# Node features prepared during the index stage, in-degrees carried by the edge sums, and the flag in the count stage's tail

## What was changed

During the index stage, all features are loaded by ScalarE's queue into memory that `AT` takes later, split into `parts` by ScalarE and GpSimd, and turned by TensorE; the load of each index list is cut into 96 partitions and 1. In the count stage the ring of edge attributes has a column of ones beside it, so the sums' column 128 is the in-degree; ScalarE, not GpSimd, issues the store of the sums, and the flag is computed behind the last window. The start stage loads all edge sums at once, takes `inv` and `ind` from their last column and keeps each as one row in memory; later stages read that row broadcast to 128 partitions.

```diff
-def phase_index(nc, d, src, dst):
+def phase_index(nc, d, x, src, dst):
...
+        flat = d["AT"][:].rearrange("p k n -> p (k n)").bitcast(F32)
+        xall, xrest = (flat[:, j * KB * D:(j + 1) * KB * D].rearrange("p (k f) -> p k f", f=D) for j in range(2))
+        xts = flat[:, 2 * KB * D:2 * KB * D + ROWS]
+        pieces = ((0, 8), (8, 16), (16, 24), (24, 25))
+        groups = [(g, min(g + 4, KB)) for g in range(0, KB, 4)]
...
+        even = full // 16 * 16
         @block.sync
...
-                sp.dma_start(ids[0:full, n, :], ap[0:full * 512].rearrange("(q e) -> q e", e=512)).then_inc(loaded, 16)
+                sp.dma_start(ids[0:even, n, :], ap[0:even * 512].rearrange("(q e) -> q e", e=512)).then_inc(loaded, 16)
+                sp.dma_start(ids[even:full, n, :], ap[even * 512:full * 512].rearrange("(q e) -> q e", e=512)).then_inc(loaded, 16)
...
+            for i, (a, b) in enumerate(pieces):
+                last = min(len(groups), (b + 3) // 4)
+                sp.wait_ge(x_moved, last)
+                sp.dma_start(d["xT"][:, a * P:b * P], xts[:, a * P:b * P]).then_inc(x_out, 16)
+            sp.wait_ge(x_out, 16 * len(pieces))
+        def low_part(pool, i):
+            a, b = pieces[i]
+            pool.wait_ge(x_mid, i + 1)
+            nc.gpsimd.tensor_tensor(parts[:, a:b, 2, :], xrest[:, a:b, :], parts[:, a:b, 1, :], ALU.subtract).then_inc(x_lo, 1)
         @block.gpsimd
...
+            for i, (a, b) in enumerate(pieces):
+                pool.wait_ge(x_hi, i + 1)
+                nc.gpsimd.tensor_tensor(xrest[:, a:b, :], xall[:, a:b, :], parts[:, a:b, 0, :], ALU.subtract).then_inc(x_rest, 1)
+                if i:
+                    low_part(pool, i - 1)
+            low_part(pool, len(pieces) - 1)
+        @block.scalar
...
+            def moved(g):
+                a, b = groups[g]
+                act.wait_ge(x_turned, g + 1)
+                nc.scalar.copy(xts[:, a * P:b * P], d["agg"][:, g % 2, 0:(b - a) * P]).then_inc(x_moved, 1)
+            def middle(i):
+                a, b = pieces[i]
+                act.wait_ge(x_rest, i + 1)
+                nc.scalar.copy(parts[:, a:b, 1, :], xrest[:, a:b, :]).then_inc(x_mid, 1)
+            for i, (a, b) in enumerate(pieces):
+                act.wait_ge(*piece_in(i))
+                nc.scalar.copy(parts[:, a:b, 0, :], xall[:, a:b, :]).then_inc(x_hi, 1)
+                for g in range(len(groups)):
+                    if group_piece(g) == i:
+                        moved(g)
+                middle(i)
         @block.tensor
...
+            for g in range(2):
+                turn(g)
             pe.wait_ge(floats, 1)
...
             nc.tensor.matmul(row_ps[:], ones[:], spread[:], start=True, stop=True).then_inc(row, 1)
+            for g in range(2, len(groups)):
+                turn(g)
             pe.wait_ge(done, 1)
 def phase_build(nc, d, edge_attr):
...
-        ring = m.sb("ring", [P, SRING, GT, D])
+        ring = m.sb("ring", [P, SRING, GT, D + 1])
...
+        vector, tensor, sync = to_flag(nc, m, d, "flag", most, MOST_EXACT, seg_ps[0][0:1, 0:P])
         @block.gpsimd
...
+            nc.gpsimd.memset(ring[:, :, :, D:D + 1], 1.0).then_inc(consts, 1)
...
-                    pool.dma_start(d["se"][bass.ds(w * WIN, WIN), :], seg[:, u, :]).then_inc(stored[u], 16)
         @block.vector
...
+            dve.wait_ge(emptied, NWIN + 2)
+            vector(dve, nc.vector.tensor_reduce(most[:], d["bound"][:], AX.X, ALU.max))
         @block.tensor
...
-                    ins = nc.tensor.matmul(seg_ps[u][:, 0:D], hot_d[:, j, :], attr, start=opens and j == 0, stop=True, skip_group_check=True)
+                    ins = nc.tensor.matmul(seg_ps[u][:, 0:D + 1], hot_d[:, j, :], attr, start=opens and j == 0, stop=True, skip_group_check=True)
         @block.scalar
...
+                act.wait_ge(emptied, w + 3)
+                waited(act, past_act)
+                act.dma_start(d["se"][bass.ds(w * WIN, WIN), :], seg[:, u, :]).then_inc(stored[u], 16)
-def phase_flag(nc, d):
...
-def phase_start(nc, d, x, repeats):
+def phase_start(nc, d, repeats):
...
         @block.sync
+            for c in range(NC):
+                sp.dma_start(se[:, chunk(c), :], rows_of(d["se"], c)).then_inc(s_in[c], 16)
...
+            for j, name in enumerate(("inv", "ind")):
+                sp.dma_start(d[name].rearrange("a (b p) -> (a b) p", p=SN), rows[j * NB:(j + 1) * NB, :]).then_inc(r_out, 16)
+            for c in range(NC):
+                sp.wait_ge(moved, c + 1)
+                sp.dma_start(d["meT"][:, c * CH:(c + 1) * CH], mean_e[:, c % 2, :]).then_inc(e_out[c % 2], 16)
...
         @block.vector
+            for c in range(NC):
+                dve.wait_ge(s_in[c], 16)
+            degree = se[:, :, D]
+            nc.vector.tensor_scalar(least[:], degree, 1.0, None, ALU.max).then_inc(v, 1)
...
+            for c in range(NC):
+                nc.vector.tensor_tensor(se[:, chunk(c), 0:D], se[:, chunk(c), 0:D],
+                                        scale[:, 0, chunk(c)].unsqueeze(2).to_broadcast([SN, SUB, D]), ALU.mult).then_inc(mean, 1)
             dve.wait_ge(dest_r, 1)
             repeats.block(dve, rep, rep_past, 0, 0)
...
-                for k in range(KB):
-                    ins = nc.tensor.matmul(in_degrees(c), ones[:], d["AT"][:, k, bass.ds(c * CH, CH)],
-                                           start=(k == 0), stop=(k == KB - 1), skip_group_check=True)
...
-                sp.dma_start(inv[:], d["inv"][:, cols]).then_inc(q["i_in"], 16)
+                sp.dma_start(inv[:], d["inv"][:, cols].to_broadcast([P, CH])).then_inc(q["i_in"], 16)
...
-        dram("inv", [P, ROWS])
-        dram("ind", [P, ROWS])
-        dram("se", [NPAD, D])
+        dram("inv", [1, NPAD])
+        dram("ind", [1, NPAD])
+        dram("se", [NPAD, D + 1])
```

More of the change, by code:

```diff
@@ L97, in phase_index, with piece_in, group_piece @@
             "padded", "loaded", "consts", "v", "floats", "bounds", "tp", "row", "done", "turned"))
+        flat = d["AT"][:].rearrange("p k n -> p (k n)").bitcast(F32)
+        xall, xrest = (flat[:, j * KB * D:(j + 1) * KB * D].rearrange("p (k f) -> p k f", f=D) for j in range(2))
+        xts = flat[:, 2 * KB * D:2 * KB * D + ROWS]
+        parts = d["parts"]
+        pieces = ((0, 8), (8, 16), (16, 24), (24, 25))
+        real = N - (KB - 1) * P
+        x_in = [m.sem(f"x_in{i}") for i in range(len(pieces))]
+        x_zero, x_hi, x_rest, x_mid, x_lo, x_turned, x_moved, x_out = (m.sem(n) for n in (
+            "x_zero", "x_hi", "x_rest", "x_mid", "x_lo", "x_turned", "x_moved", "x_out"))
+        groups = [(g, min(g + 4, KB)) for g in range(0, KB, 4)]
+        def piece_in(i):
+            return x_in[i], 16
+        def group_piece(g):
+            return next(i for i, (a, b) in enumerate(pieces) if a <= groups[g][0] < b)
         block = ctx.enter_context(nc.Block())
         full = NQ - 1
+        even = full // 16 * 16
         @block.sync
@@ L112, in _ @@
             nc.gpsimd.memset(ids[:, 1, :], PADW).then_inc(padded, 1)
+            nc.gpsimd.memset(xall[:, KB - 1, :], 0.0).then_inc(x_zero, 1)
             nc.gpsimd.iota(first[:], [[-2, NQ], [-1, 2]], base=NG, channel_multiplier=0,
@@ L119, in _ @@
             nc.gpsimd.memset(ones[:], 1.0).then_inc(consts, 1)
+            for i, (a, b) in enumerate(pieces):
[5 more added lines that the diff above has]
+        @block.scalar
+        def _(act):
+            for i, (a, b) in enumerate(pieces[:-1]):
+                act.dma_start(xall[:, a:b, :], x[a * P:b * P, :].rearrange("(k p) f -> p k f", p=P)).then_inc(x_in[i], 16)
+            act.wait_ge(x_zero, 1)
+            act.dma_start(xall[0:real, KB - 1, :], x[(KB - 1) * P:N, :]).then_inc(x_in[-1], 16)
+            def moved(g):
[13 more added lines that the diff above has]
+                middle(i)
         @block.vector
@@ L128, in step @@
                 dve.wait_ge(v, steps[0])
-            dve.wait_ge(loaded, 96)
+            dve.wait_ge(loaded, 128)
             nc.vector.tensor_scalar(part[:, 1, :], ids[:, 1, :], 5, None, ALU.logical_shift_right)
@@ L182, in _, with turn @@
         def _(pe):
+            def turn(g):
+                a, b = groups[g]
+                pe.wait_ge(*piece_in(group_piece(g)))
+                if g >= 2:
+                    pe.wait_ge(x_moved, g - 1)
+                for k in range(a, b):
+                    ins = nc.tensor.transpose(d["agg"][:, g % 2, (k - a) * P:(k - a + 1) * P], xall[:, k, :], d["ident"][:])
+                ins.then_inc(x_turned, 1)
+            for g in range(2):
+                turn(g)
             pe.wait_ge(floats, 1)
@@ L266, in phase_build @@
         hot_d = m.sb("hot_d", [P, GT, WIN])
-        ring = m.sb("ring", [P, SRING, GT, D])
-        seg = m.sb("seg", [WIN, 2, D])
+        ring = m.sb("ring", [P, SRING, GT, D + 1])
+        seg = m.sb("seg", [WIN, 2, D + 1])
+        most = m.sb("most", [P, 1])
         cnt_ps = [m.ps(f"cnt_ps{i}", [P, 2, 512]) for i in range(2)]
```

(163 more changed lines are left out.)

## What the kernel has to compute

```python
# first network (SAGE), twice:
s    = segment_sum(x[src], dst);  deg = segment_sum(ones, dst)
out  = (s / maximum(deg, 1)) @ W_l + x @ W_r + b
# second network: attention with the 8 best edges of each source node
# third network (GRU over messages), twice:
act_e = concatenate([h[dst], h[src], e]) @ Wm.T + bm
a     = segment_sum(act_e, dst) / maximum(deg, 1)       # so the mean of e over in-edges is needed
h     = gru_cell(a, h, Wih, Whh, bih, bhh)
# fourth network: two sums over the edges, then h @ W + b
# x = layernorm(x + network(x)) after each of the four
```

## The kernel as it stood

| | us |
|---|---|
| median of 3 runs | 2666.78 |
| the profiled execution's own time | 2666.3 |
| its span in the profile | 2664.4 |
| TensorE busy | 2091.0 |
| VectorE busy | 1748.7 |
| GpSimd busy | 842.0 |
| ScalarE busy | 829.5 |

### Its profile

The page is one execution under the profiler, slowest core; times in us unless marked ns, Lnnn a source line. Parts: engine busy times, 40 slices in busy tenths (PEclk is TensorE's granted clock), DMA queues, the critical chain, the costliest instruction groups (busy, mean ns, idle before and its releaser), DMA issues. The chain is left out here.

```text
span 2664.4 us, 39514 instructions
## 1 busy us (share of the span) xinstructions
PE 2091.0 (78%) x8265; PEld 833.0 (31%) x8266; DVE 1748.7 (66%) x3558; ACT 829.5 (31%) x1572; POOL 842.0 (32%) x944
## 2 busy tenths in 40 slices
PE   4988887747887986787787777777873797998998
PEld 1333333323443651121121111111211354544454
DVE  4877777746786556998898898988984242332112
ACT  0123334431010114555555555555551121221000
POOL 1001111110000003777777777777777000000000
PEclk9999999988898995555555555556555898998999
DMA  1222222214112220111111111111111333221110
GB/s 41 81 77 77 74 77 73 73 35 133 55 57 82 64 54 12 16 20 17 19 17 20 20 16 20 18 18 20 17 19 19 113 107 89 58 71 56 57 32 24
DMA packets 204782, 129.58 MB, mean 49 GB/s; under 512 B 34200, under 2 KB 203898, under 8 KB 204744
## 3 DMA queue, kind: packets, MB, share of 16 engines
q1 hardware_dynamic: 176008, 114.32, 14.6%
q0 software_dynamic: 28736, 14.77, 4.0%
HBM read 95.68 MB, written 33.32 MB: 48 GB/s over the span
## 5 line engine op out<-in xcount | busy, mean ns | idle before, releaser
L1374 POOL DMA_INDIRECT g_parts<-heads,at_rowno x800 | 767.8, 960 | 284.6 <-issue 255.7
L817 PE MATMUL g_agg<-g_AT,g_parts 128*128 (+1 forms) x2625 | 525.7, 361 | 45.3 <-PEq L882 36.1
L1421 PE MATMUL at_s_ps<-at_none,at_identb 128*128 128x448 bf16 x700 | 372.0, 531 | 239.4 <-ACT g_parts L1460 138.7
L1422 PE MATMUL at_s_ps<-at_ajp,at_pick 12*128 12x448 bf16 x700 | 369.7, 528 | 0.0
L817 PEld LDWEIGHTS g_agg<-g_AT,g_parts 128*128 128x128 bf16 x2625 | 259.8, 100 | 302.0 <-PEq L882 37.9
L367 PE MATMUL bd_cnt_ps<-bd_hot_hd,bd_hot_lo 128*128 128x512 bf16 x586 | 226.1, 390 | 97.8 <-DVE bd_hot_hd L342 79.7
L342 DVE TENSOR_SCALAR bd_hot_hd<-bd_codes,bd_shifts,gi_places 128x800 bf16<-128x800 int16 x586 | 282.4, 482 | 0.0
L341 DVE TENSOR_SCALAR bd_hot_lo<-bd_low,gi_lows 128x128 bf16<-128x128 int16 x586 | 147.9, 252 | 143.7 <-issue 104.4
L1460 ACT COPY at_S<-at_s_ps 128x448 f32<-128x448 f32 x350 | 181.8, 533 | 164.0 <-PE at_s_ps L1422 112.4
L1421 PEld LDWEIGHTS at_s_ps<-at_none,at_identb 128*128 128x128 bf16 x700 | 73.4, 105 | 487.0 <-ACT g_parts L1460 238.3
L1460 ACT COPY g_parts<-at_s_ps 128x448 f32<-128x448 f32 x350 | 181.0, 531 | 129.7 <-PE at_s_ps L1422 122.2
(11 more groups left out here) (345 smaller groups left out, 2183.0 us busy)
## 6 DMA issues: line engine op xcount, KB each, us to landing
bd_ring<-in_edge_attr SPq DMA_DIRECT2D x293, 128.0 KB, 2.1
g_parts<-heads,at_rowno POOLq DMA_INDIRECT x800, 2.4
g_parts<-ptab SPq DMA_DIRECT2D x12, 672.0 KB, 5.8
ptab<-g_stage SPq DMA_DIRECT2D x14, 336.0 KB, 2.9
c_inv<-inv SPq DMA_DIRECT2D x14, 224.0 KB, 2.6
c_xT<-xT SPq DMA_DIRECT2D x14, 224.0 KB, 2.7
g_meT<-meT SPq DMA_DIRECT2D x14, 224.0 KB, 2.5
g_ind<-ind SPq DMA_DIRECT2D x14, 224.0 KB, 2.6
```

Of the source, the lines that this page charges most:

```text
L817: ins = nc.tensor.matmul(out, d["parts"][:, k, part, :], d["AT"][:, k, bass.ds(c * CH, CH)], start=(k == 0 and part == 0), stop=(k == KB - ...
L1374: nc.gpsimd.indirect_dma_start(G[:, k, :], None, heads, bass.IndirectOffsetOnAxis(ap=rowno[:, k:k + 1], axis=0)).then_inc(q[f"gath{half}"] ...
L1421: nc.tensor.matmul(s_ps[n % SIDES][:, 0:CH], identb[:], none[:, cols], start=True, stop=False)
L1422: nc.tensor.matmul(s_ps[n % SIDES][:, 0:CH], pick[:, h, :], ajp[:, cols], start=False, stop=True).then_inc(q["smm"], 1)
```

## Measured

Faster: a run takes 2.6% less time than it did.

The changed kernel takes 2597.65 us (median of 4 runs, 2596.88 to 2598.40) against 2665.86 us for the kernel before in the same comparison: 68.2 us less, a ratio of 0.9743 with a 95% interval of 0.9732 to 0.9755. The profiled execution has a span of 2595.0 us, against 2664.4 us before.

A forecast was written before the change was run, and what follows sets the result against it. Where the change acts, three short stages, each closed by a barrier, were taken to bound the kernel one after the other. Index, count matrix, flag and start terms gave 2666.8 + 0 + 1 - 5 - 46 = 2617 us, range 2603 to 2633.

The forecast's parts named there:

- 46 us off this stage: Start stage: the feature split and seven degree rounds leave, 78.6 us becomes about 32 us, so minus 46 us.
- the load of all edge sums: Start stage: loading 1.6 MB of edge sums takes about 14 us, up to 18 for shorter rows.
- 4 us for start and scales: Start stage: 4 us allowed for start and scales within the about 32 us that stay.
- The scaling of the sums: Start stage: scaling seven chunks on VectorE at about 0.6 us each takes 4.3 us.
- the repeat block: Start stage: one repeat block of four pairs of passes, 1.86 us per pair over 784, stays at 7.8 us.
- dropping the separate stage that computes the flag: End of count stage: the flag's few steps run while the last sums are stored, minus 5 us.
- the prediction's line for the count stage: Count matrix: 129 columns for 128 in two small products and a store moved to ScalarE, plus 1 us.
- the indices 8 to 10 us earlier: Index stage: splitting the 97-partition load into 96 and 1 brings indices some 8 to 10 us earlier.
- a feature chain that might end after VectorE: Index stage: a new ScalarE and GpSimd chain may end after VectorE; stage put at no change, give or take 6 us.
- The prediction's way to be slower: Later stages: 42 loads of `inv` and `ind` each 2 us longer, 84 us, kernel about 2701 us; slower 0.02.

## Afterwards

### Why the prediction missed, point by point

**The main cause.** Half of the gain is that the start stage no longer has seven rounds of degree products, reciprocals and stores. With these rounds put back alone, the start stage took 57.6 us instead of 23.1, and the kernel 2631.3 us instead of 2597.65. In their place the in-degree is column 128 of edge sums that are computed anyway: one 129th column made the count stage no longer (540.0 us before and after), and the reciprocal is one operation of 0.33 us over 112 x 28 instead of seven of 2.94 us. Stage by stage, from the traces, in us: rounds -34.5, features out of the start stage -21.0, features into the index stage +14.5, index lists' loads split -14.7, GpSimd relieved of the stores of edge sums -8.1, no separate flag stage -3.4. The two figures for the features are differences between stages; no run moves the features alone. The sum is -67.2 of the 69.4 us between the two spans.

**The start stage: mechanism right, size too small.** The prediction took 46 us off this stage, with 32 us staying. 23.1 us stayed. The term that failed was the load of all edge sums, put at 14 to 18 us from one load of 672 KB that landed after 5.8 us. It took 9.4 us: 1.62 MB at 172 GB/s, where 672 KB in 5.8 us are 119. Two things can explain the difference, and no run separates them. Scaling one load's landing by bytes counts its fixed part over again: by the two loads of the kernel before, 224 KB in 2.8 us and 672 KB in 5.8, that part is about 1.3 us, an estimate. And with seven loads in flight the 16 DMA engines were busy nine tenths of the time or more from 585.6 to 592.4 us. A second term, 4 us for start and scales, measured 1.9 us (0.6 us from the load's end to the first scaling, 1.3 us from the last operation to the next stage). The scaling of the sums (4.2 us against 4.3) and the repeat block (7.7 against 7.8) came out as put; the 7.8 us need two short operations besides the four pairs, which make 7.4 us at 1.86 each.

**The flag: the step that failed most for its size.** The prediction took 5 us off for dropping the separate stage that computes the flag, against 11.8 us measured between the last copy of the edge sums and the next stage. It quoted the 14.36 us that the reduction for the flag had waited and gave no cause for them; the steps of the flag stage with its store took only 3.4 us (588.34 to 591.75 us). With the stores of edge sums handed back to GpSimd alone, 8.1 us of the gap returned; with the separate stage put back alone, 3.4 us. Moving these stores from GpSimd to ScalarE stood in the prediction's line for the count stage, which came to plus 1 us, when it was the larger part of the gain at this place.

**The index stage: right at about zero, from two sizes that were both too small.** The prediction expected the indices 8 to 10 us earlier and a feature chain that might end after VectorE, and left the stage as it was. The kernel before with nothing but the index lists' loads split had its indices 14.7 us earlier, ended its index stage 14.7 us earlier and took 14.1 us less in all. In the changed kernel the features take this back: the indices come at 11.53 us and not 7.40, two of VectorE's operations stretch from 0.42 and 0.69 us to 2.34 and 2.49, and the chain of features goes on from 29.03 us, when the table is there, to 35.09. That a loss of 14.5 us met a gain of 14.7 was luck. Much of the chain is waiting: ScalarE stood idle for 12.02 us, until 24.64 us, for TensorE to turn the next features, and GpSimd for 10.84 us behind it. TensorE's program puts all turns but those of the first two groups behind the window products, which began at 19.85 us on a result of VectorE, and ScalarE's program copies a piece's turned features before it goes on splitting the piece. No run changes this order, so what another one would give back is open. As it stands, moving the features out of the start stage was worth 21.0 - 14.5 = 6.5 us, not 21.

**Broadcast loads.** The prediction's way to be slower was that the 42 later loads of `inv` and `ind`, which read one row 128 times, each cost 2 us on the path. A cost is visible in one group of loads and not on the path. In the first network the loads of `inv` land after a median of 3.1 us in the changed kernel and in the two variants that keep the broadcast, and after 2.5 or 2.6 us in the three kernels without it. The loads of `ind` show nothing of the kind: they land after 4.6 us in the changed kernel and 2.6 in the one before, but after 4.4 also in the kernel with the rounds put back, which has no broadcast. From the end of the start stage on, the changed kernel took 1988.2 us and the one before 1989.9. The kernel with the rounds put back took 1986.8 there, and the one with the stores on GpSimd, which has the broadcast, 1985.3: differences of this size are within the spread between kernels, and no gain or loss is read from them.

**The sum.** From the forecast 2617 us to the measured 2597.65 it is 19.4 us: 9.5 in the start stage, 6.8 at the flag, 1.1 in the count stage, 0.2 in the index stage and 1.8 behind them, the last inside the spread.

### What to carry to other kernels

When a sum over rows is computed anyway, a column of ones beside the data gives the count as well; here that cost no measurable time, and the count came on 112 partitions once instead of as 128 copies. Read the gap at a stage's end for each engine on its own: an engine that only issues stores can hold the barrier after everyone else is done. Work moved into an idle stage costs what that stage could have been without it, so price the shorter stage, here 21.4 us, and not the one that is there. And see where the moved work stands in the program of every engine that it shares: here TensorE's part of it came behind products that wait for VectorE, and two other engines stood idle for it.

### What the runs showed of the hardware

A load over 97 partitions ran at 26 GB/s where 96 and 1 reached bursts of 250 GB/s. The Trainium skill's page "DMA: Bandwidth & Descriptors", in the section "Why a DMA increments its semaphore by 16 and not by 1", says that a transfer is spread over the largest number of engines, up to 16, that divides the outer dimension of both its source and its destination; 97 is a prime, 96 is a multiple of 16. By that rule the first load runs on one engine and the second on 16, and the traces agree: with 97 partitions the packets took 4.8% of 16 engines' time between 2 and 24 us, that is 16.9 us of engine time, while traffic ran for some 15 us: about one engine. With 96 and 1 the engines' mean busy share reached nine tenths.

VectorE waited for GpSimd. In the changed kernel a VectorE shift that takes 0.42 us alone began at 12.88 us and ended at 15.22, just after GpSimd's subtract had ended at 14.95; the next one, 0.69 us alone, took 2.49 us and ended just after GpSimd's next subtract. In the kernel before with nothing but the index lists' loads split, where GpSimd is idle then, both ran at 0.42 and 0.69 us. GpSimd's two subtracts took 2.25 and 2.30 us, against 2.12 when VectorE was idle. The Trainium skill's page "SBUF — State Buffer", section "Summary: rules for kernel authors", has this as a full block: when VectorE runs in a two-port mode, or has two inputs from the on-chip memory while GpSimd's operation reads that memory too, the second to issue waits for the first to finish. The trace agrees for these two operations as far as the waiting goes; whether the shift ran in a two-port mode no row shows.

Giving 98 small stores to GpSimd held the barrier 8.1 us longer than giving them to ScalarE, though the last of them was issued at the same time to within 0.8 us (577.16 and 576.38 us) and the DMA view stands at 0 GB/s from 578.8 us to the end of that wait at 587.94. What GpSimd does in that time no row shows.
